# A four-layer graph network: a rewrite of its start, its norms, its scores and its last supports

### Which function is being tuned?

```python
h = relu(layernorm(x))                        # before every layer
# layer 0, 8 heads of 32:
Xp = h @ Wp + bp;  Xc = Xp @ C.T
x = x + relu(tanh(A * (Xc @ Xp.T)) @ Xp)      # per head
# layer 1:
L = (A + I) * dinv[:, None] * dinv[None, :]   # dinv = (degree + 1) ** -0.5
x = x + L @ (h @ W + b)
# layer 2:
Wh = h @ W
e = leaky_relu(Wh @ a1 + (Wh @ a2).T, 0.2)
att = softmax(where(A > 0.5, e, -9e15), axis=1)
x = x + elu(att @ Wh)
# layer 3:
y = relu(A @ (h @ W1) + b1)
y = relu(A @ (y @ W2) + b2)
x = x + A @ (y @ W3) + b3
```

### What was edited?

- Scores: four banks instead of two, so one step issues all four heads of a chunk one after the other; the masks and tanh stay in two halves.
- First stream: transposed, relu'd and projected graph by graph in fp32, without halves. The other streams keep the halves. Statistics and normalisation of layer 0 go by graph instead of by pair.
- Attention columns (`Wa` times `a`): four multiply-and-sum instructions on VectorE in place of eight matmul records, and `a` is loaded broadcast in place of `w_attT`.
- Layers 1 and 2: ScalarE subtracts the mean and applies relu; the factor `rstd` is applied when the matmul's result is taken out (`gcn_out`, `wh_out`). GpSimd makes no shift there.
- leaky_relu becomes ScalarE's Prelu inside `z_out`; VectorE's `leaky` is gone.
- Supports 2 and 3 multiply in fp32, by graph; their halves (`conv_halves` on VectorE, the rounded weights) are gone. `conv3`, `residual3` and `store` go by graph.
- All lists have new orders, which may differ from step to step, so waits count with `nth`. The loads' order changes too; warm-up matmuls 12 to 11.

```diff
-    adj_mask=(12.38, 17.64, 35.7, 37.58),
-    project=(9.1, 10.41, 16.13, 19.61),
-    att_columns=(8.33,),
-    load_x=(0, 2, 3, 5),
-    load_heads=(1,),
-    load_att=(7,),
+    transpose0g=(5.01, 5.94),
+    relu0g=(5.53, 6.46),
+    project0g=(6.25, 7.3),
+    project=(None, 13.11, 14.53, 21.16),
+    adj_mask=(10.39, 16.27, 23.57, 18.17),
+    att_cols=(16.77,),
+    load_x=(0, 1, 3, 5),
+    load_heads=(2,),
+    load_att=(16,),
...
+def nth(name, i):
+    return sum(when is not None and when <= START[name][i] for when in START[name])
...
-        score_ps = ctx.enter_context(nc.psum_tensor("score_ps", [P, HALF, KC * PN], f32))
-        second = [ctx.enter_context(nc.psum_tensor(f"second{s}", [P, PD], f32)) for s in range(STREAMS - HALF)]
-        spare = [t[:] for t in second] + [score_ps[:, r, :] for r in range(HALF)]
+        score_ps = ctx.enter_context(nc.psum_tensor("score_ps", [P, HPC, KC * PN], f32))
+        spare = [score_ps[:, r, :] for r in range(HPC)]
...
-                sp.dma_start(WaT[:], w_attT).then_inc(s_w_attT, 16)
+                sp.dma_start(a_sb[:], a_rows.partition_broadcast(P)).then_inc(s_a, 16)
...
+            def centre(l):
+                def step(q):
+                    s, g = divmod(q, PAIR)
+                    act.wait_ge(s_negmean[l], nth(f"negmean{l}", q))
+                    nc.scalar.activation(xn[s][:, g, :], x_res[s][:, g, :], ACT.Relu,
+                                         bias=shift[s][:, g:g + 1]).then_inc(s_norm[l], 1)
...
-                nc.scalar.activation(wh[s][:, g, :], bank_of(q)[:, 0:D + 2], ACT.Identity).then_inc(s_wh, 1)
+                act.wait_ge(s_rstd[2], nth("scale2", q))
+                act.wait_ge(s_wh_ps, nth("wh", q))
+                nc.scalar.activation(wh[s][:, g, :], bank_of(q)[:, 0:D + 2], ACT.Identity,
+                                     scale=rstd[s][:, g:g + 1]).then_inc(s_wh, 1)
...
-                nc.scalar.activation(probs[s][:, g, :], bank_of(q)[:, 0:N], ACT.Identity,
-                                     bias=wh[s][:, g, D + 1:D + 2]).then_inc(s_z, 1)
+                nc.scalar.activation(probs[s][:, g, :], bank_of(q)[:, 0:N], ACT.Prelu,
+                                     bias=wh[s][:, g, D + 1:D + 2], alpha=SLOPE).then_inc(s_z, 1)
...
+            def att_columns():
+                dve.wait_ge(s_a, 16)
+                dve.wait_ge(s_w_att, 16)
+                for k in range(KC):
+                    for t in range(2):
+                        nc.vector.scalar_tensor_tensor(
+                            out=a_products[:, 2 * k + t, :], in0=Wa_sb[:, k, 0:D], scalar=1.0, in1=a_sb[:, t, :], op0=ALU.mult,
+                            op1=ALU.mult, accum_out=Wa_sb[:, k, D + t:D + t + 1]).then_inc(s_wa, 1)
...
+                nc.vector.scalar_tensor_tensor(out=u[s][:, part(g, D)], in0=bank_of(q)[:, 0:D], scalar=rstd[s][:, g:g + 1],
+                                               in1=bg_sb[:, 0, :], op0=ALU.mult, op1=ALU.add).then_inc(s_gcn, 1)
...
+            def project_first(g):
+                pe.wait_ge(s_w_heads, 16)
+                pe.wait_ge(s_first, nth("relu0g", g))
+                for f in range(KC):
+                    for k in range(KC):
+                        last = mm(bank[0][:, PN * f + N * g:PN * f + N * (g + 1)], Wp_sb[:, k, part(f, P)],
+                                  hT[0][:, k, part(g, N)], k == 0, k == KC - 1)
+                last.then_inc(s_proj_first, 1)
...
+            def scores(s):
+                if s > 0:
+                    pe.wait_ge(s_masked[0], nth("mask_scores0", s - 1))
+                    pe.wait_ge(s_masked[1], nth("mask_scores1", s - 1))
+                pe.wait_ge(s_transT, nth("transform_out", s))
+                for f in range(KC):
+                    for g in range(PAIR):
+                        for r in range(HPC):
+                            last = mm(score_ps[:, r, PN * f + N * g:PN * f + N * (g + 1)],
+                                      uT[s][part(r, DH), f, part(g, N)], hT[s][part(r, DH), f, part(g, N)])
+                last.then_inc(s_scores_ps, 1)
...
-                    for g in range(PAIR):
-                        last = by_nodes(bank[s][:, part(g, D)], PAIR * s + g, Wc_r[l + 1], hT_r[s])
+                    for k in range(KC):
+                        last = mm(bank_of(q)[:, 0:D], hT[s][:, k, part(g, N)], Wc_sb[l + 1][:, k, :], k == 0, k == KC - 1)
```

More of the change, by code:

```diff
@@ L29 @@
[L29 to L52, removed]
@@ L77 @@
[L77 to L84, removed]
@@ L93 @@
[L93 to L96, removed]
[L97 to L110 removed]
+    heads_hi=(5.79,),
@@ new lines @@
+    heads_lo=(7.64,),
+    gcn_hi=(23.21,),
+    gcn_lo=(25.57,),
+    att_cols=(16.77,),
+    att_hi=(18.31,),
+    att_lo=(19.75,),
+    conv1_w_hi=(32.81,),
+    conv1_w_lo=(38.54,),
+    bias_less_one=(35.42,),
+    stats0=(3.07, 4.0, 7.08, 6.75, 8.91, 8.35, 10.9, 10.57),
+    variance0=(3.52, 4.45, 7.53, 8.24, 9.54, 8.8, 12.23, 13.48),
+    scale0=(3.73, 4.66, 7.74, 8.49, 10.02, 9.26, 12.43, 13.95),
+    normalise0=(4.56, 5.49, 9.24, 9.65, 11.23, 10.09, 15.96, 15.66),
+    transpose0g=(5.01, 5.94),
@@ new lines @@
+    relu0g=(5.53, 6.46),
+    project0g=(6.25, 7.3),
+    project_out=(8.48, 14.77, 19.3, 23.73),
+    transform=(9.35, 15.95, 20.3, 24.65),
+    transform_out=(10.51, 17.01, 21.74, 25.81),
+    to_nodes=(12.67, 19.32, 26.27, 27.68),
+    nodes_out=(13.34, 20.05, 27.5, 31.12),
+    scores=(11.16, 18.35, 22.58, 26.71),
+    mask_scores0=(14.2, 19.53, 25.08, 27.89),
+    tanh0=(15.48, 20.79, 27.98, 29.33),
+    mask_scores1=(12.34, 21.0, 23.93, 29.03),
+    tanh1=(13.82, 22.26, 26.55, 31.6),
+    attend=(17.25, 23.55, 29.08, 32.7),
@@ new lines @@
+    attend_out=(18.83, 24.86, 30.38, 34.25),
+    back=(19.86, 25.83, 31.03, 35.47),
+    residual0=(20.67, 22.47, 26.46, 30.17, 32.09, 31.75, 36.96, 36.63),
+    degrees=(18.35, 22.14, 15.34, 16.45),
+    adj_mask=(10.39, 16.27, 23.57, 18.17),
+    lap_a=(18.8, 26.81, 29.41, 16.89),
+    lap_b=(21.75, 13.19, 27.92, 20.99),
+    lap_c=(30.36, 31.68, 33.01, 24.97),
+    transpose0=(None, 10.31, 12.13, 16.81),
+    relu0=(None, 10.99, 12.86, 17.49),
+    relu0_lo=(None, 11.62, 13.59, 18.68),
+    project=(None, 13.11, 14.53, 21.16),
@@ new lines @@
+    stats1=(23.24, 22.91, 26.91, 30.62, 33.94, 32.42, 37.62, 37.29),
+    variance1=(23.84, 23.75, 27.57, 31.33, 34.98, 33.13, 39.76, 39.85),
+    negmean1=(24.1, 23.96, 27.78, 31.54, 36.21, 33.61, 39.97, 40.11),
+    normalise1=(24.44, 25.33, 28.92, 33.33, 37.12, 33.84, 43.0, 40.34),
+    scale1=(28.68, 24.24, 33.75, 32.28, 37.81, 36.35, 41.33, 43.62),
+    transpose1=(25.61, 30.31, 30.64, 34.32, 38.33, 34.54, 44.54, 41.87),
+    relu1=(26.29, 30.86, 32.55, 35.23, 38.75, 34.96, 45.42, 42.48),
@@ new lines @@
+    relu1_lo=(27.24, 31.42, 33.6, 36.3, 39.94, 35.49, 46.13, 42.94),
+    gcn=(28.22, 31.99, 34.76, 37.62, 40.62, 35.95, 46.86, 43.61),
+    gcn_out=(30.95, 33.22, 35.91, 40.6, 41.69, 37.95, 49.14, 44.75),
+    laplacian=(31.56, 33.8, 36.75, 41.33, 42.3, 38.55, 50.0, 45.89),
+    residual1=(32.75, 34.6, 38.66, 42.07, 43.64, 39.38, 50.67, 46.97),
+    stats2=(34.27, 35.16, 41.08, 42.61, 45.46, 40.27, 51.38, 47.63),
+    variance2=(35.07, 35.82, 42.52, 43.27, 46.46, 40.99, 51.82, 48.63),
+    negmean2=(35.28, 36.07, 42.99, 43.48, 46.66, 41.19, 52.25, 48.83),
@@ new lines @@
+    normalise2=(36.7, 36.3, 43.41, 45.01, 46.89, 41.43, 52.48, 49.06),
+    scale2=(37.08, 40.25, 47.85, 45.44, 48.98, 44.35, 53.12, 52.39),
+    transpose2=(37.4, 37.18, 44.32, 45.58, 48.29, 42.09, 53.05, 49.78),
+    relu2=(37.87, 37.6, 44.74, 46.09, 49.79, 42.74, 53.82, 50.41),
+    relu2_lo=(38.33, 39.05, 47.97, 46.64, 50.34, 44.03, 54.26, 51.05),
+    wh=(38.98, 39.7, 48.51, 47.57, 50.86, 44.76, 55.32, 51.58),
+    wh_out=(39.9, 41.07, 50.05, 48.58, 52.1, 45.68, 57.65, 53.21),
+    spread=(40.42, 41.76, 52.74, 49.23, 52.85, 46.32, 58.63, 53.79),
@@ new lines @@
+    z_out=(40.82, 42.23, 53.57, 49.54, 54.08, 46.63, 59.1, 54.33),
+    logits=(41.41, 43.36, 53.97, 50.05, 54.59, 47.35, 59.5, 55.16),
+    exp=(41.84, 44.09, 54.58, 50.67, 54.97, 47.69, 59.85, 56.34),
+    reciprocal=(42.46, 44.69, 55.1, 51.71, 55.78, 49.08, 60.56, 58.31),
+    normalise_probs=(42.64, 45.08, 55.28, 51.89, 55.96, 49.7, 60.74, 58.49),
+    product=(43.09, 46.43, 56.04, 53.36, 56.47, 50.43, 61.39, 59.18),
+    elu_exp=(43.82, 47.3, 57.38, 55.35, 57.11, 51.32, 62.03, 61.46),
+    elu_relu=(44.36, 48.3, 59.78, 55.84, 57.53, 52.24, 65.76, 62.47),
@@ new lines @@
+    residual2=(45.13, 48.74, 60.23, 56.29, 57.98, 52.69, 66.21, 63.3),
+    stats3=(45.8, 49.52, 60.68, 56.73, 58.42, 55.45, 66.65, 63.75),
+    variance3=(46.55, 49.96, 61.12, 57.18, 58.87, 56.17, 67.1, 64.94),
+    scale3=(46.8, 50.17, 61.33, 57.43, 59.08, 56.38, 67.7, 65.15),
+    normalise3=(48.07, 51.59, 62.83, 59.35, 60.24, 58.01, 69.03, 67.19),
+    residual2_bias=(63.13, 62.38, 68.75, 69.5, 66.2, 66.95, 71.0, 70.25),
+    ah=(49.33, 52.3, 63.55, 60.5, 60.95, 58.74, 71.6, 69.43),
```

(207 more changed lines are left out.)

334 lines of the change are left out of this document (131 added, 203 removed).

### What did one profiled run look like?

One profiled execution on the slowest core, in us unless ns is written; L12 is line 12 of the kernel. 1 busy time (PEld: TensorE's weight loads), 2 busy tenths in 40 slices (PEclk: granted clock), 3 DMA queues, 4 the chain that ended last, 5 costly groups with the idle time before them and its releaser, 6 DMA issues.

```text
span 105.8 us, 2261 instructions; the slowest of 8 cores (104.7 to 105.8 us)
## 1 busy us (share of the span) xinstructions
PE 93.2 (88%) x792; PEld 82.8 (78%) x792; DVE 72.0 (68%) x214; ACT 65.8 (62%) x152; POOL 55.4 (52%) x152
## 2 busy tenths in 40 slices
PE   6942499999999996899999999788899999999970
PEld 6931399979988784688799978477798999999950
DVE  0407766038565498599999999899999528725380
ACT  5021202359579987696877899999786787275300
POOL 3113034007168999909776799599999960000000
PEclk9999555599999999999999999999999999999999
DMA  2799987991000000000000000000000000000245
GB/s 75 146 251 274 264 195 78 171 175 14 0 0 0 6 0 3 3 9 0 0 0 6 0 0 0 0 0 0 9 0 0 0 3 0 6 0 0 99 147 151
DMA packets 6155, 5.52 MB, mean 52 GB/s; under 512 B 640, under 2 KB 5376, under 8 KB 6144
## 3 DMA queue, kind: packets, MB, share of 16 engines
q1 hardware_dynamic: 6144, 5.38, 22.4%
HBM read 4.33 MB, written 1.05 MB: 51 GB/s over the span
## 4 chain that ended last, share of the span: by engine, by line
PE 51%; POOL 15%; DVE 12%; DMA 7%; SPq 4%; ACT 4%; issue 3%; DVEq 0%; POOLq 0%
PE bank L727 31%; PE score_ps L727 8%; DMA WaT<-w_attT 7%; PE second L727 6%; POOL rstd L373 3%; POOL W_r_lo L355 2%; DVE x_out L711 2%; PE bank L797 2%; ACT xn L458 2%; POOL shift L377 1%; POOL probs L405 1%; DVE probs L659 1%; POOL lapT L395 1%; POOL dinv L391 1%; DVE x_res L690 1%
## 5 line engine op out<-in xcount | busy, mean ns | idle before, releaser
L458 ACT ACTIVATE xn<-x_res,shift,rstd 128x256 f32<-128x256 f32 x24 | 14.4, 601 | 5.0 <-POOL shift L377 4.7
L373 POOL TENSOR_TENSOR rstd<-rstd,minus_half 128x1 f32<-128x1 f32 (+1 forms) x28 | 17.1, 611 | 0.3
L367 POOL TENSOR_TENSOR rstd<-meanvar,eps 128x1 f32<-128x1 f32 (+1 forms) x28 | 5.9, 209 | 16.4 <-DVE meanvar L585 11.7
L628 DVE TENSOR_TENSOR scores_sb<-score_ps,adjT 128x1024 f32<-128x1024 f32 x8 | 9.8, 1221 | 5.8 <-PE score_ps L727 5.6
L568 DVE BATCH_NORM_STATS2 stats<-x_res 128x6 f32<-128x256 f32 x24 | 9.4, 414 | 0.1
L727 PE MATMUL bank<-W_r_hi,hT_r_hi 128*128 128x256 f32 x32 | 9.4, 294 | 0.0
L727 PE MATMUL score_ps<-hT,uT 32*128 32x128 f32 x128 | 9.3, 283 | 0.0
L727 PEld LDWEIGHTS score_ps<-hT,uT 32*128 32x128 f32 x128 | 7.8, 186 | 1.6 <-issue 1.2
L727 PE MATMUL bank<-W_r_hi,hT_r_lo 128*128 128x256 f32 x32 | 8.9, 278 | 0.0
L727 PE MATMUL bank<-W_r_lo,hT_r_hi 128*128 128x256 f32 x32 | 8.9, 278 | 0.0
L483 ACT ACTIVATE scores_sb<-scores_sb 128x1024 f32<-128x1024 f32 x8 | 8.4, 1056 | 0.6 <-DVE scores_sb L628 0.6
(11 more groups left out here) (197 smaller groups left out, 318.6 us busy)
## 6 DMA issues: line engine op xcount, KB each, us to landing
out_x<-x_out SPq DMA_DIRECT2D x8, 128.0 KB, 2.3
x_in<-x SPq DMA_DIRECT2D x3, 256.0 KB, 6.5
W_sb<-w_conv SPq DMA_DIRECT2D x3, 256.0 KB, 8.3
adjT<-adj_t SPq DMA_DIRECT2D x4, 128.0 KB, 6.7
adj_in<-adj SPq DMA_DIRECT2D x4, 128.0 KB, 5.7
x_in<-x SPq DMA_DIRECT2D x2, 128.0 KB, 2.6
Wp_sb<-w_heads SPq DMA_DIRECT2D x1, 256.0 KB, 4.3
WaT<-w_attT SPq DMA_DIRECT2D x1, 256.0 KB, 7.9
```

The costliest lines, as they stand in the source:

```text
L367: nc.gpsimd.tensor_tensor(inv_std, meanvar[s][:, graphs, 1], eps[:, graphs], ALU.add).then_inc(s_veps[l], 1)
L373: nc.gpsimd.tensor_tensor(inv_std, inv_std, minus_half[:, graphs], ALU.pow).then_inc(s_rstd[l], 1)
L458: nc.scalar.activation(xn[s][:, g, :], x_res[s][:, g, :], function, bias=shift[s][:, g:g + 1], scale=rstd[s][:, g:g + 1]).then_inc(s_norm[ ...
L628: nc.vector.tensor_tensor(masked.rearrange("p r (c n) -> p (r c) n", n=PN), score_ps[:].rearrange("p r (c n) -> p (r c) n", n=PN), adjT[s] ...
```

### What were the times without the change?

| what | before |
|---|---|
| time, median of 3 runs | 107.36 us (107.01 to 107.45) |
| profiled execution: first to last instruction of its slowest core | 105.8 us |
| spans of the 8 cores in it | 104.7 to 105.8 us |
| TensorE busy | 93.2 us (88%), 792 matmul records |
| VectorE busy | 72.0 us (68%), 214 instructions |
| ScalarE busy | 65.8 us (62%), 152 instructions |
| GpSimd busy | 55.4 us (52%), 152 instructions |
| loads of x, adjacency, weights | 4.33 MB read |

### What did the forecast say?

The prediction took TensorE and the engines feeding it to set the time. Its terms, −3 − 1.8 − 1 − 2.2 + 2.9 − 1 = −6.1 us, gave 101.3 us, between 97.0 and 105.0.

### What happened to the run time?

The edit saved 6.8% of the run time.

The changed kernel takes 100.28 us (median of 4 runs, 99.55 to 101.70) against 107.19 us for the kernel before; the ratio is 0.9316, with an interval of 0.9241 to 0.939.

A forecast was written before the change was run, and what follows sets the result against it.

The forecast's parts named there:

- VectorE makes the attention columns, so that load no longer blocks TensorE: Kernel start: TensorE, which waited until 13.0 us for the attention weights, is freed of that load; useful start near 8 us.
- The start, −3 − 1.8 − 1 us: Start: 3 us from starting earlier with one stream, 1.8 us from column matmuls that leave, 1 us from the low clock.
- the clock's 3.9 us: TensorE, 13 to 22 us: the granted clock of 0.57 cost 9 × (1 − 0.57) = 3.9 us, of which 1 counted.
- The scores, −2.2 us: Score matmuls: four row groups together take 4.4 us less; half counted, as masks and tanh limit the same stage.
- The tail +2.9: Tail: support steps as fp32 pairs take 0.43 us instead of 0.34; 32 steps make it 2.9 us longer.
- the middle −1 us: Middle: VectorE loses two layers' halves and leaky, GpSimd the shift before each norm; 1 us of shorter waits.
- The forecast's +1.9 us: Tail and middle taken together: +2.9 us for the fp32 supports and −1 us for shorter waits.
- The way to slower: ScalarE: Prelu needs another activation table, up to sixteen loads of 1.28 us, ending near 114 us; slower overall had 0.09.
- The 114 us: Device time near which the kernel would end if Prelu's table loads on ScalarE occurred.

### Why the prediction came out as it did

The forecast, 101.3 us for a measured 100.28, was right in its total. It was not right in its parts: the start gained more than its terms allowed, and a wait that the forecast denied gave up to 8.5 us back, on six of the eight cores. That the two cancelled is luck: with `w_att` and `a`, the two loads for the attention columns, issued earlier and nothing else altered the kernel takes 96.23 us, below the forecast's range of 97.0 to 105.0.

**The main cause.** Layer 0 starts without a gap: of the way from 107.19 to 100.28 us this is the largest share that a run shows. The first stream is normalised before VectorE waits for the second stream's x, and is projected in fp32 without halves; TensorE has work right behind its warm-up, and its clock stays full. On core 3, where nothing held it up later, the first scores start at 11.9 instead of 22.6 us, the clock from 13 to 22 us is 1.00 instead of 0.57, and the core takes 91.4 instead of 105.8 us. Two runs show that the gap matters: with the attention columns out of the way the kernel took 97.93 us; with the first stream put back to halves as well, 101.71 us; with the fp32 kept and only VectorE's old wait for x put back, 100.57 us. In that last run, a core whose first projection came 0.9 us later than another's ended 4.0 us later, with those 16 records spread over 3.3 instead of 1.7 us (421 against 275 ns each). So 2.6 to 3.8 us of device time are shown for the gap; the rest of what the start gained is read from the traces. Layer 0 is also shorter once the scores have begun, 17.1 instead of 24.3 us from the first to the last of them on core 3; the four row groups are a part of that, the rest was not separated. The Trainium skill, "TensorE: Matmul & The Clock Gate", section "Loop structure matters more than you think", has a near pattern: with a long DMA wait before every matmul TensorE runs at half rate. The traces agree with the half rate, and show it behind a single wait: with the first stream in halves core 0's clock was 0.50 from 9 to 13 us, behind a wait of 2.8 us that ended at 9.6 us, and in the changed kernel it fell in mid-kernel too (core 0: a wait of 4.7 us, a clock of 0.75 in that stretch and 0.82 in the next).

**"VectorE makes the attention columns, so that load no longer blocks TensorE": this step failed.** The columns now wait for `w_att` in VectorE's list instead of for `w_attT` in TensorE's, and `w_att` also went almost to the end of the load queue. It landed at 24.1 us on the slowest core, VectorE waited 5.2 us in its list, ScalarE 5.5 behind it, TensorE 4.7 behind both. Of the 8.5 us by which that core ends behind core 3, which waited only 0.2 us, 1.2 us are there by the first scores (13.1 against 11.9 us) and 8.6 by the last (37.6 against 29.0). Issuing `w_att` and `a` earlier, with every list unchanged, took the kernel to 96.23 us: 4.1 us by the medians. Moving the columns late in the lists instead gave 97.93 us; VectorE is full where they then stand (8.00 of 8 us from 30 to 38 us).

**The start, −3 − 1.8 − 1 us: too small.** The forecast put the useful start near 8 us, and the first projection does start at 6.5 to 7.7 us on the eight cores, where it was 13.5 to 14.8. But of the 5 us from 13 to 8 it counted 3, and of the clock's 3.9 us it counted 1. On core 3 the scores begin 10.7 us sooner, with none of the clock loss left. It also read the start as a wait for the attention weights. In the kernel before, TensorE waits longer for VectorE's normalisation, which stands behind the second stream's x:

```profile
PE bank L778 <- DVE xn L595: 3.6, 2, 3.0
PE second L727 <- DMA WaT<-w_attT: 1.3, 1, 1.3
```

**The scores, −2.2 us: near in size, by another way.** Four row groups bring a step to 1.10 us as forecast (2 × 1.09 before). The forecast took 4.4 us off TensorE and counted half, because masks and tanh limit the stage. Going back to two groups within the new step lengthened it by only 0.55 us, 2.2 us in all; the time rose by 1.06 us, and the median core's span by 1.8 us, so most of the 2.2 us was on the path. The old two banks were not put back. The Trainium skill, "TensorEngine Tiling (Array Packing)", section "PSUM Bottleneck", names the limit that was counted: after a fourfold speed-up the copy out of PSUM may bound. Here the two masks of a stream, 1.22 us each, do outlast its score step, but they did not hide the longer step.

**The tail +2.9 and the middle −1 us: the pace right, the sum not seen.** The fp32 support costs the 0.43 us of the forecast. On core 3, from layer 1's first statistics to the last output row it is 64.7 us after and 65.0 before; from the last score matmul to that row it is 59.6 after and 55.7 before. The forecast's +1.9 us lies between −0.3 and +3.9. What the supports cost and what the relief of the other engines paid back was not tried.

**The way to slower**, up to sixteen table loads for Prelu, did not occur: Prelu brought no load of its own, and the kernel has one, 1.28 us, as before. The 114 us given for it are not worked out: sixteen loads would be 20.5 us.

What stays open: why `w_att` lands at 18 us on one core and at 24 on another, under the same program; and why TensorE idled for 2.3 and 1.7 us inside one score step, with no wait in the profile, on the slowest cores of two executions (98.3 us with the columns late, 97.4 us with `w_att` issued earlier). Which of the other changes carry the rest of the gain was not separated either; reordering the start of the old kernel alone gave 107.21 to 114.32 us, so that order alone is not the cause.

### What carries over to other kernels?

With fixed lists, moving a load's consumer to another engine moves the wait; ask where that list will stand when the load lands on the worst core, and look at all cores, since the slowest sets the time. The first microseconds behind a warm-up are worth more than they look: there, cores that began their first projection about 1 us later ended 2 to 4 us later. Where an earlier stage starts sooner, its loads are due sooner, so read the load queue again in the new order.

### What did the runs show of the hardware?

- By the timeline, score matmuls on two groups of 32 rows took 1.16 us for 16 records as a step of their own, but only 1.72 us for two such rounds back to back; on four groups, 32 records took 1.17 us.
- The granted clock in the rows did not show every slow stretch: with VectorE's old wait for x put back, core 1 is listed at 1.00 from 9 to 13 us, while its 16 fp32 matmul records of the first projection (8.7 to 12.0 us) took 421 ns each, like those of its warm-up (428 ns on average), against 275 ns on core 0.
- The same load in the same queue place took from 7.7 us (core 3) to 11.7 us (core 0) to land in the changed kernel, and the issue of the last two `adj` loads ahead of it took 1.08 and 2.83 us.
